# Moving an edge walk's gathers into a ring, and its loads to another engine's queue

## The chip, the cores and the metric

One core of one Trainium2 chip runs the whole program. The metric is the device time of one execution in microseconds, the median of several runs. Engines are named as the profile names them: PE (matrix multiplies; PEld its weight loads), DVE (vector engine), ACT (scalar engine), POOL (GpSimd) and SP (which only issues and signals). A "q" behind an engine's name marks work of its instruction sequencer, such as starting a DMA.

## The reference

A graph attention layer over 200,000 edges sorted by their target, and then a mixture of experts whose gates come from a second, small attention over 131,072 edges. Cut to what matters here:

```python
q, k, v = (x @ Wq + bq), (x @ Wk + bk), (x @ Wv + bv)          # 6250 nodes, 8 heads of 32
logits  = einsum('ehd,ehd->eh', q[dst], k[src]) / sqrt(32)
expv    = exp(logits - segment_max(logits, dst)[dst])
agg     = segment_sum(expv / denom[dst] * v[src], dst)          # softmax over a node's edges
y       = layernorm(x + gelu(agg + x @ Wskip + bskip))
# routing: h = y @ W_gat (16 columns); the same kind of softmax over 131,072 edges and self loops,
# scores -> top 2 of 4 experts -> gates; out = sum_e gate_e * (gelu(y @ W1_e) @ W2_e)
```

## The kernel before, in words

The program runs in stages, each closed by a barrier: tables of the edges (`edge_tables`), a sort of the routing edges, the projections (which store K and V of a node as one row of 512 float32 in `kv_d`, and Q in three bf16 parts in `q3_d`), the **edge walk** (`attend`), the node update, the **routing walk** (`route_experts`, which also runs the experts' matmuls), and the gates.

**The edge walk.** Edges lie in 391 groups (`NG`) of four tiles of 128. The nodes lie in 49 windows of 128. A step handles one group against one window; a group that holds edges of two windows is handled in two steps, so that there are 439 steps (`RUN`). Tables `w_tab` and `g_tab` tell each engine which window and which group a step has; an engine reads them into a register (`load`, line 642). All engines run the same loop: step 0, then 12 passes of 36 steps (`PASS`) in a hardware loop, then 6 more. One step on each engine:

- DVE (`body`, lines 723 to 763): scan of the running maxima (`running`), `tile_max`, scaling of the sums, `m_new`, the window offsets `off` of step s+4 (line 686), `m_fall`, `prod` = K times Q of step s+2 (line 692), `seg_max`, `m_all`, `dl`, `lg` of step s+2 (line 696, row sums of `prod`), `msg` of step s (line 758, V times weights), adding the sums.
- ACT (lines 803 to 812): `fac` (waits for `m_fall`), `square` and `oh` of step s+4 (the one-hot matrix, from `off`), the weights p in `msg` (line 808, waits for `dl`), a copy of the group's node indices into `idx` (line 797), `oh32`, and the copy `ohT` of step s+4 (line 801, waits for PE's transposes).
- PE (lines 860 to 871): reference maxima, the sums of step s-1, the transpose of `lg` of s+2 (line 840), twelve small matmuls for the maxima (lines 847 to 849), the transposes of the one-hot of s+4 (line 825), Q of s+3 (line 833).
- POOL (lines 647 to 662): four indirect DMAs a step, each gathering 128 rows of `kv_d` into one of six `KV` buffers, after `msg` of six steps before has freed it. A group handled in two steps is gathered twice.
- SP (lines 666 to 681): two loads a step, Q's window (line 671) and the reset rows (line 673), seven steps ahead.

**The routing walk** has 128 groups of eight tiles, each gathered once into a ring of 32 groups, in 176 steps. SP watches the gathers: after group n has landed it publishes `tiles`, then reads from `rlast_tab` the step that uses the old group of slot n+1 last, waits for it and raises `used` (lines 1223 to 1229). POOL needs `used` for each group from the 33rd on (line 1216).

Of the kernel before, what the change touches and what calls it, by code (L numbers as in the profile page):

```python
# [17 lines left out]
F32 = mybir.dt.float32  # L18
I32 = mybir.dt.int32
# [23 lines left out]
AHEAD = 4  # L43
LOADS = RUN + LOOP - 1
# [49 lines left out]
def edge_tables(nc, k, src, dst):  # L94

    with ExitStack() as ctx:
# [17 lines left out]
        gstep = sb("gstep", [P, NS], F32)  # L114
        bank = [ctx.enter_context(nc.psum_tensor(f"et{i}", [P, 512], F32)) for i in range(4)]
# [6 lines left out]
        with nc.Block() as block:  # L122
# [29 lines left out]
            def _(v):  # L152
# [41 lines left out]
                d.on(v.tensor_scalar(k.g_tab[:, :], gstep[0:1, :], float(NG - 1), float(G), ALU.min, ALU.mult))  # L194

            @block.tensor
            def _(pe):
# [12 lines left out]
                pe.matmul(bank[3][:, 0:NS], ones[:, :], passed[:, :], start=True, stop=True).then_inc(mm, 1)  # L210

# [379 lines left out]
def attend(nc, k):  # L591
# [4 lines left out]
    with ExitStack() as ctx:  # L596
        sb = lambda n, s, d: ctx.enter_context(nc.sbuf_tensor(n, s, d))
        ps = lambda n, s, d: ctx.enter_context(nc.psum_tensor(n, s, d))
        idx = [sb(f"idx{i}", [P, G], I32) for i in range(LOOP)]
# [17 lines left out]
        KV = [sb(f"KV{i}", [P, G, 2 * D], F32) for i in range(LOOP)]  # L617
# [6 lines left out]
        names = ("idx", "idx_seen", "off", "square", "oh", "turned", "ohT", "q", "prod", "lg", "lgT", "running", "small",  # L624
# [3 lines left out]
        kv_landed = [nc.alloc_semaphore(f"at_kv_landed{i}") for i in range(LOOP)]  # L628
# [4 lines left out]
        def walk(eng, body):  # L633
            body(Step(0, 0), True, True)
            with eng.Fori(0, PASSES) as j:
                for c in range(PASS):
                    body(Step(j * (PASS // LOOP), c + 1), False, c + 1 == PASS)
            for c in range(REST):
                body(Step(PASSES * (PASS // LOOP), c + 1), False, c + 1 == REST)
# [4 lines left out]
        with nc.Block() as block:  # L644
            @block.gpsimd
            def _(pool):
                def gather(s, first):
                    if not first:
                        pool.wait_ge(ok["msg"], s.v - (LOOP - 1))
                    pool.wait_ge(ok["idx"], s.v + 1)  # L650
                    pool.sem_inc(ok["idx_seen"], 1)
                    for t in range(G):
                        pool.indirect_dma_start(out=KV[s.slot][:, t, :], out_offset=None, in_=k.kv_d,  # L653
                                                in_offset=bass.IndirectOffsetOnAxis(ap=idx[s.slot][:, t:t + 1], axis=0)
                                                ).then_inc(kv_landed[s.slot], 16)
                for i in range(LOOP):
                    gather(Step(0, i), True)
                with pool.Fori(1, LOADS // LOOP) as j:
                    for c in range(LOOP):
                        gather(Step(j, c), False)  # L660
                for s in kv_landed:
                    pool.wait_ge(s, 16 * G * (LOADS // LOOP))

            @block.sync
            def _(sp):
                def resets(s, first):
                    if not first:
                        sp.wait_ge(ok["running"], s.v - (LOOP - 1))
                        sp.sem_inc(ok["resets_seen"], 1)
                    w = load(sp, k.w_tab, s, NW - 1)  # L670
                    sp.dma_start(q3[s.slot][:, :], k.q3_d[bass.ds(w * P, P), :]).then_inc(window_landed[s.slot], 16)
                    g = load(sp, k.g_tab, s, NT - G)
                    sp.dma_start(reset[s.slot][:, :], k.reset_d[bass.ds(g, G), :, :].rearrange("t h p -> (t h) p")
                                 ).then_inc(window_landed[s.slot], 16)
                for i in range(LOOP):
                    resets(Step(0, i), True)
                with sp.Fori(1, LOADS // LOOP) as j:
                    for c in range(LOOP):
                        resets(Step(j, c), False)
                for s in window_landed:  # L680
                    sp.wait_ge(s, 32 * (LOADS // LOOP))

            @block.vector
            def _(v):
                def offsets(s, g):
                    v.tensor_scalar(off[s.slot][:, :], k.dst_f[:, bass.ds(g, G)], -1.0, k.wbase[:, bass.ds(s.v, 1)],  # L686
                                    ALU.mult, ALU.add).then_inc(ok["off"], 1)

                def product(s):
                    v.wait_ge(kv_landed[s.slot], (s.turn + 1) * (16 * G))  # L690
                    v.wait_ge(ok["q"], s.v + 1)
                    v.tensor_tensor(prod[:, :, :], KV[s.slot][:, :, 0:D], Q[s.offset % 2][:, :, :], ALU.mult).then_inc(ok["prod"], 1)  # L692

# [10 lines left out]
                def segment_max(s, g):  # L704
# [17 lines left out]

                def body(s, first, last):


                    own = first or s.offset == 1
                    w = load(v, k.w_tab, s, NW - 1) if own else held["w"]
                    w_last = None if first else load(v, k.w_tab, s + (-1), NW - 1) if own else held["w_last"]
# [10 lines left out]
                    if not own:  # L739
                        offsets(s + AHEAD, held["g_ahead"])  # L740
# [3 lines left out]
                    g = load(v, k.g_tab, s + 1, NT - G)  # L744
                    if own:
                        offsets(s + AHEAD, load(v, k.g_tab, s + AHEAD, NT - G))
                    segment_max(s + 1, g)
# [6 lines left out]
                    if more:  # L754
                        held["w"], held["w_last"] = load(v, k.w_tab, s + 1, NW - 1), w
                    v.wait_ge(ok["p"], s.v + 1)
                    m = msg[s.offset % 2]
                    v.tensor_tensor(m[:, :, :, 0:DH], KV[s.slot][:, :, D:2 * D].rearrange("p t (h d) -> p t h d", d=DH),  # L758
                                    bc(m[:, :, :, DH:HW], [P, G, HEADS, DH]), ALU.mult).then_inc(ok["msg"], 1)
                    if more:  # L760
                        held["g_ahead"] = load(v, k.g_tab, s + 1 + AHEAD, NT - G)
# [3 lines left out]
                held = {}  # L765
                for i in range(AHEAD):
                    offsets(Step(0, i), load(v, k.g_tab, Step(0, i), NT - G))
# [5 lines left out]
                segment_max(Step(0, 0), load(v, k.g_tab, Step(0, 0), NT - G))  # L773
# [3 lines left out]
                walk(v, body)  # L777
# [6 lines left out]
            def _(act):  # L784
# [18 lines left out]
                def body(s, first, last):  # L803
# [6 lines left out]
                    index(s + LOOP)  # L810
                    act.copy(oh32[s.offset % 2][:, :, :], oh[s.slot][:, :, :]).then_inc(ok["oh32"], 1)  # L811
                    turn_copy(s + AHEAD)
                for i in range(LOOP):
                    index(Step(0, i))
# [6 lines left out]
            def _(pe):  # L821
# [20 lines left out]
                def maxima(s, g):  # L842

                    pe.wait_ge(ok["seg_max"], s.v + 1)
                    for t in range(G):
                        at = max_ps[:, t * HEADS:(t + 1) * HEADS]
                        pe.matmul(at, k.ones_b[:, :], k.negbig[:, 0:HEADS], start=True, stop=False)
                        pe.matmul(at, oh[s.slot][:, t, :], bc(k.last_b[:, bass.ds(g + t, 1)], [P, HEADS]), start=False, stop=False)
                        m = pe.matmul(at, oh[s.slot][:, t, :], seg_max[:, t, :], start=False, stop=True)
# [289 lines left out]
def route_experts(nc, k):  # L1139
# [3 lines left out]
    with ExitStack() as ctx:  # L1143
# [61 lines left out]
        with nc.Block() as block:  # L1205
# [467 lines left out]
```

## Time and profile before

| | us |
|---|---|
| median of 3 runs (4807.22 to 4808.94) | 4807.64 |
| the profiled execution | 4803.2 |
| its span, first to last instruction | 4801.4 |
| edge walk in it, about | 548 to 2895 |
| routing walk in it, about | 3153 to 4662 |

The profiled execution lies 4.4 us below the median, and its span 1.8 us below its own time. The page gives busy time by engine, the trace gives each instruction's start and duration. A wait is shown as idle time ahead of an instruction together with what ended it; "issue" means that the profile shows nothing that the engine waited for.

### The profile page before, as it was taken

How to read it: one execution, taken by the hardware profiler on the slowest of the kernel's cores; microseconds unless marked ns; L12 is line 12 of the kernel's file. 1: busy time of each engine (PE TensorE's matmuls, PEld its weight loads, DVE VectorE, ACT ScalarE, POOL GpSimd, SP SyncE). 2: the span in 40 equal slices, each digit the busy share in tenths (PEclk: the TensorE clock that was granted, in tenths of full speed). 3: DMA queues.
4: the chain of work that ended last, by engine and by line, in shares of the span. 5: the costliest groups of instructions: out<-in, count | busy, mean ns of one | idle time of the engine just before them, and what ended most of it. 6: DMA issues, size and time to landing. Idle time of an engine off the chain costs nothing. (4 is left out here: it accounts for less than half of the span.)

```text
span 4801.4 us, 105090 instructions
## 1 busy us (share of the span) xinstructions
PE 3452.1 (72%) x26410; PEld 2481.0 (52%) x26411; DVE 3800.2 (79%) x11116; ACT 2247.7 (47%) x5357; POOL 2723.7 (57%) x2821
## 2 busy tenths in 40 slices
PE   0119798988988988989889892268877777776510
PEld 0104476666766766767667672245545444444310
DVE  7867799999999999999999997756655555553348
ACT  0001266666666666666666662135544444442210
POOL 0000377777777777777777770057766666666640
PEclk6559899999999999999999995579998999987755
DMA  2034677877877877778778785311111111111127
GB/s 79 0 120 182 210 245 238 247 238 238 246 239 237 245 237 243 239 238 247 236 237 246 238 247 180 102 23 28 32 27 27 27 27 27 27 27 19 19 48 286
DMA packets 383889, 732.22 MB, mean 153 GB/s; under 512 B 72787, under 2 KB 243163, under 8 KB 383323
## 3 DMA queue, kind: packets, MB, share of 16 engines
q0 software_dynamic: 174848, 476.23, 34.6%
q1 hardware_dynamic: 182490, 223.57, 14.6%
q10 hardware_dynamic: 25984, 25.69, 1.8%
q8 instruction: 254, 4.16, 0.4%
q14 instruction: 313, 2.56, 0.2%
HBM read 637.67 MB, written 87.58 MB: 151 GB/s over the span
## 5 line engine op out<-in xcount | busy, mean ns | idle before, releaser
L653 POOL DMA_INDIRECT KV<-kv_d,idx x1776 | 1739.6, 979 | 1113.3 <-issue 553.4
L1218 POOL DMA_INDIRECT re_src<-src_tab_d,rsrc x1024 | 980.7, 958 | 521.3 <-issue 283.8
L856 PE MATMUL agg_ps<-msg,oh 128*128 128x264 f32 x3512 | 917.5, 405 | 0.0
L856 PEld LDWEIGHTS agg_ps<-msg,oh 128*128 128x128 f32 x3512 | 642.1, 193 | 108.3
L833 PE MATMUL Q<-q,ohT 128*128 128x256 bf16 x5304 | 654.9, 274 | 0.0
L790 ACT ACTIVATE square<-iota_b,off 128x128 bf16<-128x128 bf16 x1772 | 559.5, 386 | 23.2 <-DVE off L686 23.2
L692 DVE TENSOR_TENSOR prod<-KV,Q 128x1024 f32<-128x1024 f32 x441 | 538.3, 1221 | 11.2 <-PE Q L833 2.6
L758 DVE TENSOR_TENSOR msg<-KV,msg 128x1024 f32<-128x1024 f32 x439 | 532.9, 1214 | 13.1 <-ACT msg L808 13.1
L696 DVE TENSOR_REDUCE lg<-prod 128x32 f32<-128x1024 f32 x441 | 533.7, 1210 | 0.1
L833 PEld LDWEIGHTS Q<-q,ohT 128*128 128x128 bf16 x5304 | 500.6, 98 | 53.1
L1424 PE MATMUL ex_y_ps<-ex_w,ex_hid 128*112 128x256 f32 x1792 | 478.9, 414 | 0.0
L1412 PE MATMUL ex_h<-acc,ex_w 128*128 (+1 forms) x896 | 445.3, 625 | 3.6 <-PEq L947 3.6
L801 ACT COPY ohT<-ohT_ps 128x512 bf16<-128x512 bf16 x443 | 259.6, 586 | 337.5 <-PE ohT_ps L825 337.5
L1343 ACT COPY re_ohT<-re_ohT_ps 128x1024 bf16<-128x1024 bf16 x179 | 181.2, 1012 | 392.9 <-PE re_ohT_ps L1386 392.1
L1424 PEld LDWEIGHTS ex_y_ps<-ex_w,ex_hid 128*112 128x112 f32 x1792 | 325.6, 192 | 64.3
L793 ACT ACTIVATE oh<-square,one 128x512 bf16<-128x512 bf16 x443 | 319.7, 722 | 14.4
L805 ACT ACTIVATE fac<-m_fall 128x8 f32<-128x8 f32 x439 | 91.6, 209 | 439.2 <-DVE m_fall L742 438.1
L1258 DVE TENSOR_TENSOR re_e<-re_src,re_dd 128x32 f32<-128x32 f32 x177 | 34.1, 192 | 327.3 <-SPq L1225 285.3
L1403 PE MATMUL re_agg<-re_split,re_oh 128*128 128x60 bf16 x1408 | 74.6, 198 | 280.3 <-DVE sums L1286 279.2
L811 ACT CAST oh<-oh 128x512 f32<-128x512 bf16 x439 | 269.3, 613 | 0.0
L1249 DVE TENSOR_SCALAR re_oh<-iota_b,re_off 128x128 bf16<-128x128 bf16 x1432 | 256.3, 272 | 6.4
L840 PE MATMUL small_ps<-ident,lg 128*32 128x128 f32 x441 | 126.3, 286 | 187.2 <-DVE lg L696 187.2
(253 smaller groups left out, 6061.4 us busy)
## 6 DMA issues: line engine op xcount, KB each, us to landing
q<-q_d SPq DMA_DIRECT2D x444, 192.0 KB
KV<-kv_d,idx POOLq DMA_INDIRECT x1776
y_d<-ex_y ACTq DMA_DIRECT2D x56, 448.0 KB
rg_ye<-y_d SPq DMA_DIRECT2D x7, 3584.0 KB, 11.7
nu_xs<-xs_d SPq DMA_DIRECT2D x7, 2688.0 KB, 11.8
re_src<-src_tab_d,rsrc POOLq DMA_INDIRECT x1024, 2.4
kv_d<-kv SPq DMA_DIRECT2D x49, 256.0 KB, 2.0
xs_d<-xs SPq DMA_DIRECT2D x49, 256.0 KB, 2.2
```

Of the source, the lines that this page charges most:

```text
L653: pool.indirect_dma_start(out=KV[s.slot][:, t, :], out_offset=None, in_=k.kv_d, in_offset=bass.IndirectOffsetOnAxis(ap=idx[s.slot][:, t:t ...
L692: v.tensor_tensor(prod[:, :, :], KV[s.slot][:, :, 0:D], Q[s.offset % 2][:, :, :], ALU.mult).then_inc(ok["prod"], 1)
L696: v.reduce_sum(lg[s.slot][:, :], prod[:, :, :].rearrange("p t (h d) -> p (t h) d", d=DH), AX.X).then_inc(ok["lg"], 1)
L758: v.tensor_tensor(m[:, :, :, 0:DH], KV[s.slot][:, :, D:2 * D].rearrange("p t (h d) -> p t h d", d=DH), bc(m[:, :, :, DH:HW], [P, G, HEADS, ...
L790: q = act.activation(square[:, t, :], k.iota_b[:, :], ACT.Square, bias=off[s.slot][:, t:t + 1])
L793: act.activation(oh[s.slot][:, :, :], square[:, :, :], ACT.Relu, bias=k.one[:, :], scale=-1.0).then_inc(ok["oh"], 1)
L811: act.copy(oh32[s.offset % 2][:, :, :], oh[s.slot][:, :, :]).then_inc(ok["oh32"], 1)
L833: m = pe.matmul(Q[s.offset % 2][:, t, :], ohT[s.slot][:, t, :], q3[s.slot][:, c * D:(c + 1) * D], start=(c == 0), stop=(c == 2))
L856: m = pe.matmul(agg_ps[:, 0:HEADS * HW], oh32[s.offset % 2][:, t, :], msg[s.offset % 2][:, t, :, :].rearrange("p h e -> p (h e)"), start=( ...
L1218: pool.indirect_dma_start(out=gs[:, t % (RING * RG), :], out_offset=None, in_=k.src_tab_d, in_offset=bass.IndirectOffsetOnAxis(ap=k.rsrc[: ...
L1412: m = pe.matmul(h_ps[f % 2][:, 0:UN], k.w1_sb[:, u.at % NE, c, f * P:(f + 1) * P], k.xT[:, bass.ds(u.block, 1), c, half * UN:(half + 1) * ...
L1424: m = pe.matmul(y_ps[w % 2][0:YN, 0:D], hid[u.at % 2][:, f, w * YN:(w + 1) * YN], k.w2_sb[:, u.at % NE, f, :], start=(f == 0), stop=(f == ...
```

## The change

The edge walk gets a ring as the routing walk has: `KV` becomes one tile of eight groups (`KVR`), each group is gathered once, straight with the indices in `src_i`, with at most four groups under way. POOL's loop is written out, and so is SP's: SP now waits for landings, publishes `tiles` and `used`, and no longer issues loads. A new table `last_tab` (one matmul and two DVE operations in `edge_tables`) holds the last step of each group. The two loads that SP issued, and the offsets `off` that DVE computed, are now issued by ACT in `fetch`, at the end of a step's work. DVE takes the ring position of a group from a register (`tiles`), and waits on a value in a register. The maxima use one wide matmul with `negbig` for all four tiles in place of four. In the routing walk SP raises `used` four groups ahead and ahead of its wait for the landing, where before it did so one group ahead and behind it.

```diff
+KVR = 8
+LEAD = 4
 def edge_tables(nc, k, src, dst):
+                v.wait_ge(mm, 3)
+                d.on(v.tensor_tensor(lasts[:, :], steps[0:1, 0:NG], bank[0][0:1, 0:NG], ALU.subtract))
+                v.wait_ge(dve, d.n)
+                d.on(v.tensor_scalar(k.last_tab[:, :], lasts[:, :], float(P + 1), None, ALU.add))
+                pe.matmul(bank[0][:, 0:NG], ones[:, :], below[:, :], start=True, stop=True).then_inc(mm, 1)
 def attend(nc, k):
-        KV = [sb(f"KV{i}", [P, G, 2 * D], F32) for i in range(LOOP)]
+        KV = sb("KV", [P, KVR * G, 2 * D], F32)
             def _(pool):
-                def gather(s, first):
-                    if not first:
-                        pool.wait_ge(ok["msg"], s.v - (LOOP - 1))
-                    pool.wait_ge(ok["idx"], s.v + 1)
...
+                for n in range(NG):
+                    if n >= 4:
+                        pool.wait_ge(kv_landed[n % 4], 16 * G * (n // 4))
+                        pool.sem_inc(ok["ring_seen"], 1)
+                    if n >= KVR:
+                        pool.wait_ge(ok["used"], n - KVR + 1)
+                    for t in range(n * G, (n + 1) * G):
+                        pool.indirect_dma_start(out=KV[:, t % (KVR * G), :], out_offset=None, in_=k.kv_d,
+                                                in_offset=bass.IndirectOffsetOnAxis(ap=k.src_i[:, t:t + 1], axis=0)
+                                                ).then_inc(kv_landed[n % 4], 16)
             def _(sp):
-                def resets(s, first):
...
+                for n in range(NG):
+                    if KVR <= n + LEAD < NG:
+                        old = n + LEAD - KVR
+                        end = sp.value_load(k.last_tab[0:1, old:old + 1], min_val=1, max_val=RUN)
+                        sp.wait_ge(ok["msg"], end)
+                        sp.sem_inc(ok["used"], 1)
+                    sp.wait_ge(kv_landed[n % 4], 16 * G * (n // 4 + 1))
+                    sp.sem_inc(ok["tiles"], G)
             def _(v):
-                def offsets(s, g):
...
+                def tiles(s):
+                    return bass.ds(group(s) & (KVR * G - G), G)
+
                 def product(s):
-                    v.wait_ge(kv_landed[s.slot], (s.turn + 1) * (16 * G))
+                    v.wait_ge(ok["tiles"], group(s) + G)
                     v.wait_ge(ok["q"], s.v + 1)
             def _(act):
-                def index(s):
+                def fetch(s, first):
+                    w = load(act, k.w_tab, s, NW - 1)
+                    if not first:
+                        act.wait_ge(ok["running"], s.v - (LOOP - 1))
+                        act.sem_inc(ok["resets_seen"], 1)
+                    act.dma_start(q3[s.slot][:, :], k.q3_d[bass.ds(w * P, P), :]).then_inc(window_landed[s.slot], 16)
                     g = load(act, k.g_tab, s, NT - G)
-                    act.copy(idx[s.slot][:, :], k.src_i[:, bass.ds(g, G)]).then_inc(ok["idx"], 1)
+                    act.dma_start(reset[s.slot][:, :], k.reset_d[bass.ds(g, G), :, :].rearrange("t h p -> (t h) p")
+                                  ).then_inc(window_landed[s.slot], 16)
+                    act.activation(off[s.slot][:, :], k.dst_f[:, bass.ds(g, G)], ACT.Identity, scale=-1.0,
+                                   bias=k.wbase[:, bass.ds(s.v, 1)]).then_inc(ok["off"], 1)
                     turn_copy(s + AHEAD)
+                    fetch(s + (AHEAD + 1), False)
             def _(pe):
                     pe.wait_ge(ok["seg_max"], s.v + 1)
+                    pe.matmul(max_ps[:, 0:TG], k.ones_b[:, :], k.negbig[:, :], start=True, stop=False)
                     for t in range(G):
-                        pe.matmul(at, k.ones_b[:, :], k.negbig[:, 0:HEADS], start=True, stop=False)
 def route_experts(nc, k):
             def _(sp):
                 for n in range(RNG):
+                    if RING <= n + LEAD < RNG:
+                        old = n + LEAD - RING
+                        end = sp.value_load(k.rlast_tab[0:1, old:old + 1], min_val=1, max_val=RSTEPS)
+                        sp.wait_ge(ok["val"], end)
+                        sp.sem_inc(ok["used"], 1)
                     sp.wait_ge(gathered[n % 4], 16 * RG * (n // 4 + 1))
                     sp.sem_inc(ok["tiles"], RG)
-                    if RING <= n + 1 < RNG:
...
-                        sp.sem_inc(ok["used"], 1)
```

ACT's queue over one step of the edge walk, before. `oh32` appears as the cast into `oh_0`; TENSOR_LOAD, REGISTER_ALU and ISA rows are register work of the sequencer.

```order
L642 ISA
L642 TENSOR_LOAD g_tab
L642 ISA x2
L797 ISA
L797 COPY idx<-src_i 128x4
L811 CAST oh_0<-oh 128x512
L801 COPY ohT<-ohT_ps 128x512 [waits at_turned]
L804 REGISTER_ALU
L805 ACTIVATE fac<-m_fall 128x8 [waits at_m_fall]
```

The same place with the change:

```order
L813 COPY ohT<-ohT_ps 128x512 [waits at_turned]
L651 ISA
L651 TENSOR_LOAD w_tab
L651 ISA x2
L804 ISA [waits at_running]
L804 DMA q_4<-q_d 128x768
L651 REGISTER_ALU
L651 TENSOR_LOAD g_tab
L651 ISA x2
L806 ISA
L806 DMA reset<-reset_d 32x128
```

Behind these rows come the offsets `off` and then the next step's `fac`. Between the copy `ohT` and that `fac`, where ACT had at most one register operation, there now stand two table reads, two DMAs and the offsets; the index copy is gone.

DVE's queue between `m_new` and `prod`, before:

```order
L738 TENSOR_TENSOR m_new<-m_all,tile_max 128x8
L686 ISA
L686 TENSOR_SCALAR off<-dst_f,wbase 128x4
L742 TENSOR_TENSOR m_fall<-m_all,m_new 128x8 [waits at_m_new]
L690 ISA
L692 TENSOR_TENSOR prod<-KV,Q 128x1024 [waits at_q,at_kv_landed0]
```

And with the change:

```order
L750 TENSOR_TENSOR m_new<-m_all,tile_max 128x8
L752 TENSOR_TENSOR m_fall<-m_all,m_new 128x8 [waits at_m_new]
L693 REGISTER_ALU
L694 REGISTER_ALU [waits at_tiles]
L695 REGISTER_ALU [waits at_q]
L695 ISA
L695 TENSOR_TENSOR prod<-KV,Q 128x1024
```

The offsets are gone from DVE, and three register operations have come in behind `m_fall`, ahead of `prod`.

## Rows read from the trace of the kernel before

**Rows 1.** Busy time by stage: us, busy us (count) of PE, PEld, DVE, ACT, POOL, clock, DMA.
```profile
580.00:2895.00 2315.00, 2077.00 (x18409) 1607.33 (x18408) 2244.05 (x5696) 1511.36 (x4382) 1717.35 (x1753) 0.99 0.79 241
3153.00:4662.00 1509.00, 1070.97 (x6922) 690.20 (x6921) 837.58 (x3765) 639.09 (x798) 981.13 (x1025) 0.87 0.16 25
```

**Rows 2.** Timeline, DVE, first pass of 36 steps: start us, duration us, instruction [idle before].
```profile
586.67 1.23 DVE L758 TENSOR_TENSOR msg<-KV,msg 128x1024 f32<-128x1024 f32 x1 [0.93 <-ACT msg L808]
...
766.49 1.22 DVE L758 TENSOR_TENSOR msg<-KV,msg 128x1024 f32<-128x1024 f32 x1
...
776.59 1.23 DVE L758 TENSOR_TENSOR msg<-KV,msg 128x1024 f32<-128x1024 f32 x1 [0.93 <-ACT msg L808]
```

**Rows 3.** Timeline, DVE, one step of the edge walk.
```profile
1501.14 1.21 DVE L758 TENSOR_TENSOR msg<-KV,msg 128x1024 f32<-128x1024 f32 x1
...
1503.37 0.15 DVE L738 TENSOR_TENSOR m_new<-m_all,tile_max 128x8 bf16<-128x8 f32 x1
1503.45 0.24 DVE L686 TENSOR_SCALAR off<-dst_f,wbase 128x4 f32 x1
1503.60 0.15 DVE L742 TENSOR_TENSOR m_fall<-m_all,m_new 128x8 f32<-128x8 bf16 x1
1503.70 1.22 DVE L692 TENSOR_TENSOR prod<-KV,Q 128x1024 f32<-128x1024 f32 x1
...
1505.11 1.21 DVE L696 TENSOR_REDUCE lg<-prod 128x32 f32<-128x1024 f32 x1
1506.24 1.21 DVE L758 TENSOR_TENSOR msg<-KV,msg 128x1024 f32<-128x1024 f32 x1
```

**Rows 4.** Timeline, ACT, the same step.
```profile
1502.32 0.59 ACT L801 COPY ohT<-ohT_ps 128x512 bf16<-128x512 bf16 x1 [0.77 <-PE ohT_ps L825]
1503.79 0.21 ACT L805 ACTIVATE fac<-m_fall 128x8 f32<-128x8 f32 x1 [0.88 <-DVE m_fall L742]
...
1505.82 0.25 ACT L808 ACTIVATE msg<-dl 128x32 f32<-128x32 f32 x1
...
1507.40 0.59 ACT L801 COPY ohT<-ohT_ps 128x512 bf16<-128x512 bf16 x1 [0.76 <-PE ohT_ps L825]
```

**Rows 5.** Timeline, PE, the same step.
```profile
1506.50 0.17 PE L847 MATMUL max_ps<-negbig,ones_b 128*128 128x8 bf16 x1
...
1506.97 0.39 PE L825 MATMUL ohT_ps<-ident_b,oh 128*128 128x128 bf16 x4
```

**Rows 6.** Timeline, SP, the same step: its two DMA starts.
```profile
1503.92 0.34 SPq L671 DMA_DIRECT2D q<-q_d  x1
1505.10 0.34 SPq L673 DMA_DIRECT2D reset<-reset_d  x1
```

**Rows 7.** By line, ACT, routing walk: its DMA starts; ns min/median/max.
```profile
L1358 ACTq DMA_DIRECT2D y_d<-ex_y x56: 323/324/411, 3216.3 to 4607.0; - x56
```

**Rows 8.** Timeline, ACT, 580 to 583.
```profile
579.99 0.59 ACT L801 COPY ohT<-ohT_ps 128x512 bf16<-128x512 bf16 x1
582.42 0.21 ACT L805 ACTIVATE fac<-m_fall 128x8 f32<-128x8 f32 x1 [1.84 <-DVE m_fall L742]
```

**Rows 9.** By line, ACT, 580 to 583: the register operation behind that `fac`.
```profile
L786 ACTq ALU_OP  x1: 35/35/35, 582.4 to 582.4; - x1
```

**Rows 10.** Timeline, DVE, routing walk: two register operations and an address ahead of L1258.
```profile
3314.87 0.35 DVE L1255 TENSOR_REDUCE re_dd<-re_d 128x64 f32<-128x192 f32 x1
3315.56 0.19 DVE L1258 TENSOR_TENSOR re_e<-re_src,re_dd 128x32 f32<-128x32 f32 x1 [0.34 <-DVE re_dd L1255]
```

**Rows 11.** Gathers of the routing walk (L1218) in 300 us: POOL busy (count), clock, DMA.
```profile
3160.00:3460.00 300.00, 227.69 (x238) 0.94 0.18 28
```

**Rows 12.** `val` of the routing walk (L1269), one a step, in 160 us: DVE busy (count), clock, DMA.
```profile
3190.00:3350.00 160.00, 6.45 (x23) 0.96 0.19 29
```

**Rows 13.** By line, those gathers: ns min/median/max, first and last start; what they waited for.
```profile
L1218 POOL DMA_INDIRECT re_src<-src_tab_d,rsrc x1024: 939/947/1328, 3153.6 to 4654.5; - x171
...
  SPq L1229: 237.5, 96
```

More of the change, by code:

```diff
@@ L623, in attend @@
         agg_ps = ps("agg_ps", [P, 512], F32)
-        names = ("idx", "idx_seen", "off", "square", "oh", "turned", "ohT", "q", "prod", "lg", "lgT", "running", "small",
+        names = ("tiles", "used", "ring_seen", "off", "square", "oh", "turned", "ohT", "q", "prod", "lg", "lgT", "running", "small",
                  "seg_max", "max", "tile_max", "m_new", "m_fall", "m_all", "fac", "dl", "p", "msg", "oh32", "agg",
@@ L684, in _, with group @@
             def _(v):
-                def offsets(s, g):
-                    v.tensor_scalar(off[s.slot][:, :], k.dst_f[:, bass.ds(g, G)], -1.0, k.wbase[:, bass.ds(s.v, 1)],
-                                    ALU.mult, ALU.add).then_inc(ok["off"], 1)
+                groups = {}
+                def group(s):
+                    if s.offset not in groups:
+                        groups[s.offset] = load(v, k.g_tab, s, NT - G)
+                    return groups[s.offset]
+                def tiles(s):
+                    return bass.ds(group(s) & (KVR * G - G), G)
                 def product(s):
-                    v.wait_ge(kv_landed[s.slot], (s.turn + 1) * (16 * G))
+                    v.wait_ge(ok["tiles"], group(s) + G)
                     v.wait_ge(ok["q"], s.v + 1)
-                    v.tensor_tensor(prod[:, :, :], KV[s.slot][:, :, 0:D], Q[s.offset % 2][:, :, :], ALU.mult).then_inc(ok["prod"], 1)
+                    v.tensor_tensor(prod[:, :, :], KV[:, tiles(s), 0:D], Q[s.offset % 2][:, :, :], ALU.mult).then_inc(ok["prod"], 1)
                 def logits(s):
@@ L721, in add_sums, with window, enter @@
                     v.tensor_tensor(sums(w), sums(w), agg_ps[:, 0:HEADS * HW].rearrange("p (h e) -> p h e", e=HW), ALU.add).then_inc(ok["acc"], 1)
+                windows = {}
+                def window(s):
+                    if s.offset not in windows:
+                        windows[s.offset] = load(v, k.w_tab, s, NW - 1)
+                    return windows[s.offset]
+                def enter():
+                    groups.clear()
+                    windows.clear()
                 def body(s, first, last):
-                    own = first or s.offset == 1
-                    w = load(v, k.w_tab, s, NW - 1) if own else held["w"]
-                    w_last = None if first else load(v, k.w_tab, s + (-1), NW - 1) if own else held["w_last"]
+                    w = window(s)
+                    w_last = None if first else window(s + (-1))
                     m_all = k.m_all[:, bass.ds(w, 1), :].rearrange("p a h -> p (a h)")
@@ L776, in _ @@
                 v.wait_ge(ok["cleared"], 1)
-                walk(v, body)
+                walk(v, body, enter)
                 end = Step((RUN - 1) // LOOP, 0)
```

66 lines of the change are left out of this document (17 added, 49 removed).

## The prediction

> **What bounds the kernel now.** I read the busy time by stage first. Two stages matter, and they have different limits. In the edge walk DVE is busy for 2244 of 2315 us, POOL for 1717; in the routing walk no engine reaches three quarters, and POOL, with 981 of 1509 us, does nothing but gather [rows 1].
>
> Then the timelines. In the edge walk DVE's `msg` marks a step: 35 steps of the first pass take from 586.67 to 766.49, 5.14 us each; the step across a pass's start takes 10.10 [rows 2]. Inside a step DVE goes from one instruction to the next: `lg` starts 1.41 us after the 1.22 us `prod` did, and `msg` 1.13 after `lg` [rows 3]. ACT is no bound but has little room: in one step it waits 0.77 us for PE's transposes and 0.88 for `m_fall` [rows 4]. So gathering a group once relieves POOL, which is not what the edge walk waits for; I count nothing for it.
>
> In the routing walk POOL is the bound. A first gather starts at 3153.6, the last of 1024 at 4654.5, and POOL waited 237.5 us in 96 pieces for line 1229, where SP raises `used` [rows 13]. These are the 96 groups behind the first 32: SP raises `used` for group n+1 only behind the landing of group n, so POOL cannot issue a group while the one before is under way. In the first 300 us, when the ring still has room, 238 gathers are issued, 1.26 us each [rows 11].
>
> **The change, part by part.**
>
> *Routing walk, the release of the ring.* Raised four groups ahead and in front of the wait for a landing, `used` is there before POOL asks for it: the step it stands for lies some 28 groups back. POOL then goes on as in its first 300 us: 1023 gathers by 1.26 us are 1289 us, and the last starts near 4443 instead of 4654, 211 us sooner. Late next is the walk itself: while gathers were ahead of it, 23 steps took 160 us, 6.96 us each [rows 12], so 176 steps need some 1225 us. That is below 1289, though not by much, and pass starts will sometimes make the walk late. I take **-205** (bounds -211 and -170).
>
> *ACT's turn.* Here is the cost. `fetch` stands between the copy `ohT` of one step and `fac` of the next. SP needs 1.18 us from one DMA start to the next, with a table read, addresses and the start of 0.34 in it [rows 6]; on ACT a DMA start takes 0.32 [rows 7], so the pitch should be the same. Two of them and `off` (0.1 to 0.2 us of a small ACT instruction) are 2.5 us from the copy to `fac`, where there are now 1.47, of which 0.88 is a wait [rows 4]. ACT's sequencer cannot do this ahead of time, during its wait for PE: at 582.42 `fac` starts after waiting 1.84 us, and the plain register operation behind it runs at 582.4, not right behind the copy of 579.99 [rows 8, 9]. What stands behind a waiting instruction waits too.
>
> What is queued behind the 2.5 us, and who waits? The weights p, and for them DVE's `msg`. Take the loop from the end of one `lg`:
> - `lg` ends at 1506.32, the copy starts at 1507.40: 1.08 us [rows 3, 4]. The twelve small matmuls from 1506.50 to 1506.97 [rows 5] become nine: -0.12. So 0.96.
> - copy to `fac`: 2.50.
> - `fac` to the end of p: 1503.79 to 1506.07, 2.28 [rows 4]; one register operation more: 2.30.
> - p to `msg`: 0.17 in this step [rows 3, 4], with an address now computed behind the wait; 0.13.
> - `msg` to the end of the next `lg`: 1501.14 to 1506.32, 5.18 [rows 3], plus 0.25 (next part): 5.43.
>
> These are 11.32 us. The loop runs from `lg` in one step to `msg` in the next and on to the `lg` after that: it spans two steps. So a step cannot be shorter than **5.66 us**; DVE then waits for p in each. Against 5.14 that is +0.52, and over 425 steps (438 intervals less 13 pass starts) **+222**. An error of 0.2 us in the sum of the loop is 42 us; bounds +150 and +300.
>
> *DVE.* Taking away `off` frees little: `prod` now starts 0.33 behind the start of `m_new`, with `off` and `m_fall` overlapped between [rows 3]. Without `off`, `m_fall` must wait for the end of `m_new` (0.15 and some 0.03), and behind it come three register operations and an address that wait with it. The routing walk shows two and an address: L1258 starts 0.34 behind the end of L1255 [rows 10]. With a third, at some 0.09, `prod` comes 0.58 behind `m_new`: the +0.25 used above. On its own it would give steps of 5.35 to 5.39.
>
> *Pass starts.* Registers are read anew, up to 1 us more; but `off` is no longer late there, and the 0.93 us wait for p [rows 2] goes. Zero, bounds -13 and +13.
>
> *Start of the walk.* ACT issues five pairs, 5 by 2.36 = 11.8 us [rows 6], before its first one-hot, in place of six index copies that it made there. **+7** (0 to 12). The new table: **+2** (0 to 4), by two small operations of the kind of `m_new` and one matmul, each with a wait.
>
> *At nothing:* SP's new work (SP has nothing else to do, and the steps it waits for are done a step earlier), POOL's waits on landings (a group is asked for six steps before its use), fewer gathers. If that cover were gone, `prod` would wait for `tiles`.
>
> **A rule against this reading.** The register operation at 582.4 stood still while `fac` waited [rows 8, 9]. The Trainium skill (Perfetto Trace Analysis, section "DVE / Act Engine Instruction") says otherwise: the sequencer pushes an instruction into a wait queue, and is free for the next one before its semaphores are satisfied. By that rule ACT would read its tables and start its DMAs while the copy still waits for PE. The loop would then lose some 1.7 of its 11.32 us, and DVE's own steps would be the longer. The trace speaks against it; it is the first rival.
>
> **The rivals.**
> 1. *ACT's loads are hidden; DVE's registers bound the step.* If the sequencer runs ahead of the waiting copy, a step takes DVE's 5.35: +0.21 by 425 is +89, and 89 + 7 + 2 - 205 = -107, so 4701. For it: ACT is busy for only two thirds of the stage [rows 1]. Against it: rows 8 and 9. It decides where the loop of 11.32 is under 10.7.
> 2. *Both are hidden.* The register operations too run beside other work, and without `off` a step takes some 5.06: -34, so 4578. Against it: L1258 visibly waits [rows 10].
> 3. *Slower still, by PE's clock.* The granted clock is 0.99 in the edge walk, where PE is busy for 90% of the time, and 0.87 in the routing walk, where it is busy for 71% [rows 1]. PE works 2077 / 439 = 4.7 us in a step; with steps of 5.66 it is busy for 83%. Should a tenth of the steps meet the lower level of 1.2 GHz, each would lose between nothing and the 3.8 us by which twice 4.7 exceeds 5.66; with 1.5 (an estimate) they add 64 us: 4898. It decides if the clock of the stage falls below 0.95.
> 4. *The release brings less.* If the walk's own pace, not POOL, ends the routing walk with lost time at each pass start, only 120 of the 205 are gained: 4919.
>
> **How the numbers follow.** -205 + 222 + 7 + 2 = +26. Against the profiled execution of 4803.2 that is 4829; the median lies 4.4 above it, so **4834**. My chances: 0.68 for this case, between 4785 and 4890; 0.16 for the first rival; 0.04 for the second; 0.06 for the third; 0.06 for the fourth. Range **4700 to 4905**: it takes in the first rival's centre, and leaves out the second and the tails. About 0.2%, or 10 us, is what can be told from no change here. The forecast case lies 26 us above the old time with some 30 us of spread: of its 0.68, 0.48 is slower, 0.12 within 0.2%, 0.08 faster. With the rivals: slower 0.60, same 0.12, faster 0.28. The sign is thus less sure than the two terms: a gain and a loss of some 200 us each nearly cancel.
>
> **What would show it.** In the routing walk: line 1229's successor no longer among POOL's waits, the last gather some 1290 us behind the first. In the edge walk: ACT's two DMA starts 1.2 us apart between the copy `ohT` and `fac`, no idle time of ACT ahead of `fac`, DVE idle for about 0.3 us ahead of each `msg` with ACT's p as releaser, and `prod` starting 0.58 behind `m_new`. I am wrong if DVE does not wait for p (then the first rival), if `m_new` to `prod` stays near 0.33 (the second), if the clock of the stage falls (the third), or if POOL still waits for SP (the fourth).

## The result: slower by 2.4%

| | before | after |
|---|---|---|
| median, us (lowest to highest) | 4808.29 (4801.28 to 4810.37) | 4923.02 (4916.04 to 4926.44) |
| ratio, 95% interval | | 1.0238 (1.0227 to 1.0249) |
| profiled execution / its span | 4803.2 / 4801.4 | 4929.4 / 4927.5 |

The forecast was 4834, at most 4905. The sign was right, and the time lies 89 us above the forecast and 18 above the range.

The trace splits it. From the first `msg` to the last the edge walk took 2313.2 us before and 2641.4 after; the routing walk's gathers, first start to last, 1500.9 and 1291.4; the first `msg` comes 8.1 later. 328.2 - 209.5 + 8.1 is 126.8, and the profiled executions differ by 126.2. (The medians differ by 114.7: neither profiled execution is among the eight runs of its median, and after's lies 6 above it, before's 5 below.)

Busy time by stage, after (columns as in [rows 1]): first the edge walk, then the routing walk.

```profile
588.00:3229.00 2641.00, 2105.20 (x17083) 1600.83 (x17082) 2278.33 (x5255) 1552.84 (x4380) 1452.13 (x1534) 0.98 0.65 190
3488.00:4787.00 1299.00, 986.82 (x6918) 636.34 (x6916) 842.38 (x3761) 639.04 (x797) 980.55 (x1024) 0.94 0.19 29
```

The routing walk does the same POOL work (981 us) in 210 us less. In the edge walk POOL is relieved (1452 us, not 1717), DVE's work hardly changes (2278, not 2244), and the stage is 326 us longer: DVE now waits. First `msg` and `prod` in the kernel before (busy us, mean ns; then the us that DVE stood idle ahead of them, and what ended most of it):

```profile
L692 DVE TENSOR_TENSOR prod<-KV,Q 128x1024 f32<-128x1024 f32 x441 | 538.3, 1221 | 11.2 <-PE Q L833 2.6
L758 DVE TENSOR_TENSOR msg<-KV,msg 128x1024 f32<-128x1024 f32 x439 | 532.9, 1214 | 13.1 <-ACT msg L808 13.1
```

And DVE's waits over the edge walk after (us in total, times, longest):

```profile
DVE msg L765 <- ACT msg L820: 201.0, 359, 4.1
DVE prod L695 <- issue: 95.5, 429, 0.9
DVE running L705 <- issue: 38.7, 11, 4.1
```

Two new waits: `msg` for ACT's p, and `prod` for DVE's own register operations ("issue"). The third, ahead of `running` at the pass starts, is as it was (42.7 before). This is one step of DVE; it answers to [rows 3]:

```profile
1500.71 1.23 DVE L765 TENSOR_TENSOR msg<-KV,msg 128x1024 f32<-128x1024 f32 x1 [0.48 <-ACT msg L820]
...
1502.94 0.15 DVE L750 TENSOR_TENSOR m_new<-m_all,tile_max 128x8 bf16<-128x8 f32 x1
1503.12 0.17 DVE L752 TENSOR_TENSOR m_fall<-m_all,m_new 128x8 f32<-128x8 bf16 x1
1503.49 1.22 DVE L695 TENSOR_TENSOR prod<-KV,Q 128x1024 f32<-128x1024 f32 x1 [0.20 <-issue]
...
1504.95 1.21 DVE L699 TENSOR_REDUCE lg<-prod 128x32 f32<-128x1024 f32 x1
1506.42 1.23 DVE L765 TENSOR_TENSOR msg<-KV,msg 128x1024 f32<-128x1024 f32 x1 [0.26 <-ACT msg L820]
```

And ACT in the same step, which answers to [rows 4, 6]: between the copy `ohT` and `fac` two DMA starts, 1.11 us apart, and `off`, where there was a wait of 0.88.

```profile
1501.33 0.59 ACT L813 COPY ohT<-ohT_ps 128x512 bf16<-128x512 bf16 x1 [0.28 <-PE ohT_ps L837]
1502.17 0.35 ACTq L804 DMA_DIRECT2D q<-q_d  x1
1503.28 0.34 ACTq L806 DMA_DIRECT2D reset<-reset_d  x1
1503.77 0.30 ACT L808 ACTIVATE off<-dst_f,wbase 128x4 f32 x1 [1.85 <-issue]
1503.97 0.19 ACT L817 ACTIVATE fac<-m_fall 128x8 f32<-128x8 f32 x1
...
1506.04 0.24 ACT L820 ACTIVATE msg<-dl 128x32 f32<-128x32 f32 x1
...
1507.23 0.59 ACT L813 COPY ohT<-ohT_ps 128x512 bf16<-128x512 bf16 x1 [0.48 <-PE ohT_ps L837]
```

In the routing walk POOL's gathers (by line: ns min/median/max, first and last start) wait for SP no more; [rows 13] had 237.5 us in 96 waits there:

```profile
L1230 POOL DMA_INDIRECT re_src<-src_tab_d,rsrc x1024: 940/947/1370, 3488.2 to 4779.6; - x171
...
  issue: 312.0, 1024
```

### The profile page after: what moved, and what is told of

It reads as the page before. It is cut to its first block and busy times, and to the rows that moved or that the text cites. A ratio compares the mean times of both kernels' runs of the same rounds, so it can differ in the third digit from the quotient of the medians.

```text
span 4927.5 us, 100853 instructions
## 1 busy us (share of the span) xinstructions
PE 3403.3 (69%) x25092; PEld 2426.2 (49%) x25093; DVE 3841.9 (78%) x10675; ACT 2290.9 (46%) x5356; POOL 2465.8 (50%) x2609
## 5 line engine op out<-in xcount | busy, mean ns | idle before, releaser
L663 POOL DMA_INDIRECT KV<-kv_d,src_i x1564 | 1481.5, 947 | 1659.5 <-issue 870.5
L808 ACT ACTIVATE off<-dst_f,wbase 128x4 f32 x444 | 132.0, 297 | 855.1 <-issue 735.4
L1437 PE MATMUL ex_y_ps<-ex_w,ex_hid 128*112 128x256 f32 x1792 | 440.0, 389 | 0.0
L1425 PE MATMUL ex_h<-acc,ex_w 128*128 (+1 forms) x896 | 409.1, 581 | 3.6 <-PEq L959 3.6
L1437 PEld LDWEIGHTS ex_y_ps<-ex_w,ex_hid 128*112 128x112 f32 x1792 | 301.9, 178 | 53.5
L875 PE MATMUL small_ps<-m_new,ohT 128*128 128x8 bf16 x1756 | 112.2, 170 | 244.3 <-DVE m_new L750 241.6
L852 PEld LDWEIGHTS small_ps<-ident,lg 128*32 128x32 f32 x441 | 41.7, 95 | 462.8 <-DVE lg L699 462.3
```

Of the source, the lines that this page charges most:

```text
L663: pool.indirect_dma_start(out=KV[:, t % (KVR * G), :], out_offset=None, in_=k.kv_d, in_offset=bass.IndirectOffsetOnAxis(ap=k.src_i[:, t:t ...
L1425: m = pe.matmul(h_ps[f % 2][:, 0:UN], k.w1_sb[:, u.at % NE, c, f * P:(f + 1) * P], k.xT[:, bass.ds(u.block, 1), c, half * UN:(half + 1) * ...
L1437: m = pe.matmul(y_ps[w % 2][0:YN, 0:D], hid[u.at % 2][:, f, w * YN:(w + 1) * YN], k.w2_sb[:, u.at % NE, f, :], start=(f == 0), stop=(f == ...
```

## The experiments

The theory after the result was that of the prediction: the loop `lg` - copy `ohT` - fetch - `fac` - p - `msg` - next `lg` spans two steps, so a step takes half of it. Rivals: DVE's register operations or the ring set the step; ACT's whole occupancy does; the gain in the routing walk has another source.

All times are medians in us, with the ratio to the kernel before run beside them. "Step" is the mean distance of two `msg` starts inside passes (427 of them), "pass start" that of the 11 across a pass's start. The names e1 to e11 are used in the text below.

| kernel | time | ratio (95%) | step | pass start |
|---|---|---|---|---|
| before | 4808.3 | 1 | 5.143 | 10.65 |
| after | 4923.0 | 1.0238 (1.0227 to 1.0249) | 5.855 | 12.85 |
| e1, release alone | 4601.9 | 0.9570 (0.9554 to 0.9586) | 5.148 | 10.67 |
| e2, after, fetch ahead of the copy | 4696.0 | 0.9770 (0.9753 to 0.9786) | 5.353 | 10.97 |
| e3, after, one read more behind fetch | 4992.7 | 1.0385 (1.0368 to 1.0402) | 6.068 | 10.58 |
| e4, after, registers early | 4903.9 | 1.0205 (1.0188 to 1.0222) | 5.776 | 12.92 |
| e5, before, loads on ACT alone | 4970.9 | 1.0338 (1.0320 to 1.0355) | 5.490 | 10.68 |
| e6, e2 and e4 together | 4645.3 | 0.9660 (0.9644 to 0.9676) | 5.210 | 11.50 |
| e7, after, the read ahead of the copy | 4899.1 | 1.0188 (1.0171 to 1.0205) | 5.863 | 10.13 |
| e8, after, narrow negbig | 4930.1 | 1.0248 (1.0231 to 1.0265) | 5.858 | 12.89 |
| e9, e1 and `off` on ACT | 4572.0 | 0.9508 (0.9492 to 0.9524) | 5.117 | 9.06 |
| e10, after, 3 reads once | 4900.8 | 1.0186 (1.0169 to 1.0203) | 5.853 | 10.22 |
| e11, after, 9 reads once | 4903.1 | 1.0195 (1.0178 to 1.0212) | 5.856 | 10.37 |

**e1: the release alone.**

```diff
 (routing walk, SP, in the kernel before)
+    if RING <= n + LEAD < RNG:  ... wait_ge(ok["val"], end); sem_inc(ok["used"], 1)
     sp.wait_ge(gathered[n % 4], ...); sp.sem_inc(ok["tiles"], RG)
-    if RING <= n + 1 < RNG:     ... wait_ge(ok["val"], end); sem_inc(ok["used"], 1)
```

> The kernel before with the routing walk's release of the changed kernel and nothing else (LEAD = 4, the slot handed back ahead of the wait for the landed group). The theory is that this part stands alone: the routing walk's gathers took 1500.9 us from the first to the last before and 1291.4 after, so 4808 - 209 = 4599 us (4590 to 4608), with the edge walk's steps left at 5.14 us. The rival: part of the 209 came from something else in the change (the edge walk's ring, SP's queue left without loads), and the release alone brings some 120, which gives 4688 us.

4601.9, 206 less than before. The gathers took 1296.5 us, and SP is gone from what they waited for:

```profile
L1219 POOL DMA_INDIRECT re_src<-src_tab_d,rsrc x1024: 940/944/1367, 3160.7 to 4457.2; - x171
its engine sat idle before it (us, times) until:
  issue: 311.9, 1024
```

The whole gain of the change is in this part, and it needs nothing of the rest.

**e2: the fetch moved ahead of the copy.**

```diff
-    turn_copy(s + AHEAD)
     fetch(s + (AHEAD + 1), False)
+    turn_copy(s + AHEAD)
```

> The changed kernel with one line moved: ScalarE issues a step's loads (fetch) before it copies ohT, not after. Nothing is removed. Theory (the two-step loop lg - ohT copy - fetch - fac - p - msg sets the step): the loads' 2.2 us leave the stretch from the ohT copy to fac, partly under the cast to oh32, the loop falls under the engines' own work, and the step falls from 5.83 to what VectorE needs alone, 5.39 (5.14 + 0.25) to 5.45 (5.71 less its 0.26 of waiting for p): 427 steps by -0.41 = -175, 4748 us (4735 to 4765). Rival (VectorE's longer register chain ahead of prod, or ring tiles that land late, sets the step): order on ScalarE is of no consequence, 4923 us. A third: ScalarE's own occupancy is the bound and nothing is hidden, 4923 as well.

4696.0: 227 us less than after, for one line's place. ACT does all it did, and now waits for `m_fall` again ahead of `fac`:

```profile
1508.94 0.60 ACT L822 CAST oh<-oh 128x512 f32<-128x512 bf16 x1
1509.32 0.35 ACTq L804 DMA_DIRECT2D q<-q_d  x1
1510.44 0.34 ACTq L806 DMA_DIRECT2D reset<-reset_d  x1
1510.92 0.30 ACT L808 ACTIVATE off<-dst_f,wbase 128x4 f32 x1 [1.38 <-issue]
1511.12 0.56 ACT L813 COPY ohT<-ohT_ps 128x512 bf16<-128x512 bf16 x1
1512.09 0.21 ACT L817 ACTIVATE fac<-m_fall 128x8 f32<-128x8 f32 x1 [0.40 <-DVE m_fall L752]
```

DVE's waits over its edge walk: p has gone from 359 waits to 5, the registers ahead of `prod` stay.

```profile
DVE prod L695 <- issue: 77.1, 337, 0.9
...
DVE msg L765 <- ACT msg L820: 6.8, 5, 2.0
```

So the ring does not set the step of the changed kernel; the place of the fetch does. (The fetch now begins beside ACT's cast, so this run alone does not rule out ACT's whole occupancy; see e7.) The expectation was 52 us too high, in two pieces. DVE alone needs 5.353 us, not 5.39 to 5.45: before's 5.143 and 0.21 of registers. And the pass starts got 1.9 us shorter each. ACT's second pause there, of which e10 tells, is still seen but smaller (ahead of `square` 14.3 us over the walk, in after 27.4); why was not tried. 427 by -0.502 and 11 by -1.88 are -235 us, against -227 measured.

**e3 and e7: one more table read, behind the fetch and ahead of the copy.**

```diff
     turn_copy(s + AHEAD)
     fetch(s + (AHEAD + 1), False)
+    load(act, k.w_tab, s, NW - 1)        (e3; in e7 it stands ahead of turn_copy)
```

> The changed kernel with one more table read on ScalarE behind each fetch, its value unused: 0.62 us by the reads in the trace (1501.333 to 1501.954). Theory (a loop over two steps): half of it per step, 427 by 0.31 = +132, 5055 us (5040 to 5070). If the loop closed in one step, the whole 0.62: +265, 5188 us. If VectorE or the ring set the step, ScalarE's 0.26 to 0.48 us of idle time a step would take most of it: +0.1 to +0.35 a step at most and without the alternation, 4923 to 5070 us, told apart by the idle time of msg ahead of which VectorE waits for p: by the theory it rises from 0.21 to about 0.5, by the rival it stays.

> The changed kernel with the same unused table read as in the run with the second read, now ahead of the ohT copy rather than behind the fetch. Theory (what counts is where it stands: ahead of the copy it runs under the cast to oh32 and ScalarE's 0.28 to 0.48 us of waiting for PE): 0, 4923 us (4913 to 4935), against +70 behind the fetch. Rival (ScalarE's whole occupancy counts, wherever it is added): +70, 4993 us.

Behind the fetch the step grew by 0.213 us; ahead of the copy by 0.008. The place counts, not the work. By itself e7 does not show that ACT has room, since its sequencer made the read beside `oh`, ahead of the cast. But an engine that was full would not wait, and in the changed kernel ACT's copy waits for PE, whose transposes of the one-hot stand behind that of `lg` in its queue, in 342 steps:

```profile
ACT ohT L813 <- PE ohT_ps L837: 168.4, 342, 2.3
```

So ACT's occupancy as a rival is out. e3's time was expected at 5055 and came to 4992.7. One reason is in ACT's rows: the read begins beside `off`, and of its 0.62 us only 0.34 lengthens the way from the copy to `fac` (2.65 to 2.99 in the median).

```profile
1500.91 0.58 ACT L813 COPY ohT<-ohT_ps 128x512 bf16<-128x512 bf16 x1 [0.56 <-PE ohT_ps L838]
...
1503.34 0.30 ACT L808 ACTIVATE off<-dst_f,wbase 128x4 f32 x1 [1.84 <-issue]
1503.98 0.21 ACT L817 ACTIVATE fac<-m_fall 128x8 f32<-128x8 f32 x1 [0.34 <-issue]
```

Half of 0.34 is 0.17 of the 0.213 us; some 0.025 of the other 0.04 lies in links where no read stands (the end of `lg` to the copy 1.11 for 1.09, `fac` to the end of p 2.34 for 2.31), and why these grew the runs don't settle. The other reason: the pass starts fell to 10.58. 427 by 0.213 less 11 by 2.27 is +66, and +70 was measured. e7 came out 24 us below after instead of equal, by its pass starts (11 by -2.72 is -30; its steps add 4).

**e4 and e6: the register operations early, in after and in e2.**

```diff
-    v.wait_ge(ok["tiles"], group(s) + G)         (both worked out between m_fall and prod)
-    KV[:, bass.ds(group(s) & (KVR * G - G), G), 0:D]
+    v.wait_ge(ok["tiles"], ends[s.offset])       (both registers are written
+    KV[:, bass.ds(rows[s.offset], G), 0:D]        behind msg, three steps ahead)
```

> The changed kernel with VectorE's two register operations on the group's number (the count to wait for and the ring row) worked out three steps ahead, right behind msg's issue, rather than between m_fall and prod: 2 by 0.088 us leave the stretch from m_new to prod (0.55 to about 0.38). Theory (they stand in the two-step loop once): 427 by -0.088 = -37, 4886 us (4875 to 4897). Rival (VectorE alone sets the step): the whole of it, 427 by -0.175 = -75, 4848 us. If ring tiles set it: 4923 us.

> The changed kernel with the loads ahead of the ohT copy and the two register operations worked out early, both at once. With the loads early the step was 5.353 us and VectorE waited 0.02 us for p, so VectorE alone sets it; theory: then the 0.175 us count whole and not by half, 427 by -0.175 = -75, 4696 - 75 = 4621 us (4610 to 4640), where the same edit in the changed kernel itself brought 19. Rival (register operations bring the same 19 in both): 4677 us.

The edit brings `prod` nearer to `m_new`, from 0.55 us to 0.40 in this step:

```profile
1507.60 0.15 DVE L766 TENSOR_TENSOR m_new<-m_all,tile_max 128x8 bf16<-128x8 f32 x1
1507.79 0.17 DVE L768 TENSOR_TENSOR m_fall<-m_all,m_new 128x8 f32<-128x8 bf16 x1
1508.00 1.22 DVE L709 TENSOR_TENSOR prod<-KV,Q 128x1024 f32<-128x1024 f32 x1
```

With the fetch late the step fell by 0.079, with the fetch early by 0.143, and there the mean from `m_fall` to `prod` fell by just that (0.374 to 0.230, pass starts left out). So the same edit counts by half inside the loop and whole where DVE sets the step, as expected. The sizes came out smaller than expected (-19 and -51 us, for -37 and -75), mostly because the 0.175 us of register work shortened the way by 0.15. e4's steps would give -34, and the profiled executions of after and e4 do differ by 32 (spans of 4927.5 and 4895.8); the medians show -19. Even with both repairs the changed kernel stays 43 us behind the release alone (4645.3 and 4601.9): no run shows that the ring gains anything in the edge walk. The ring with the loads left on SP was not run.

**e5: the loads on ACT, and nothing else, in the kernel before.**

In words:

```diff
-    SP's walk resets(s): waits for running, reads w and g, starts q3 and reset
+    fetch(s + (AHEAD + 1), False)     behind turn_copy on ACT: the same, without off
```

> The kernel before with one part of the change alone: the loads of q3 and reset move from SP's queue to ScalarE, behind the ohT copy; the slots for K and V, the offsets on VectorE and the routing release stay as they were. Theory (two-step loop through ScalarE): from the changed kernel's loop of 11.62 us the 0.25 of register work on VectorE and the 0.30 of the offsets go, 11.07 us, a step of 5.54, up to 5.65 with the scatter that the run with the early registers showed (5.776 less half of 0.25): 427 steps by +0.40 to +0.51 = +170 to +218, and 0 to 24 for the pass starts: about 5000 us (4978 to 5050). Rival (the ring and its register work made the edge walk slower, the loads lie beside other work): 4808 us.

4970.9: 163 above before, 7 below the range expected (427 by 0.347 are 148, the first `msg` comes 10 later, the pass starts are unchanged). DVE waits for p in 263 steps, 137.8 us in all. The copy to `fac` is 2.28 us here:

```profile
1506.55 0.58 ACT L797 COPY ohT<-ohT_ps 128x512 bf16<-128x512 bf16 x1
1507.39 0.34 ACTq L786 DMA_DIRECT2D q<-q_d  x1
1508.44 0.34 ACTq L788 DMA_DIRECT2D reset<-reset_d  x1
1508.83 0.21 ACT L801 ACTIVATE fac<-m_fall 128x8 f32<-128x8 f32 x1 [1.70 <-DVE m_fall L728]
```

The label behind `fac` is misleading: `m_fall` came last of the semaphores, but ACT was busy with its sequencer until 1508.78, the end of the second DMA start. This alone makes the kernel slower, with the ring and its registers absent.

**e8: the small matmuls back.**

```diff
-    pe.matmul(max_ps[:, 0:TG], k.ones_b, k.negbig, ...)              (once)
+    pe.matmul(at, k.ones_b, k.negbig[:, 0:HEADS], ...)               (in each of the 4 tiles)
```

> The changed kernel with the four small matmuls of negbig per step, as in the kernel before, rather than the one wide. Prediction's assumption: three small matmuls stand in the stretch from lg to the ohT copy, 3 by some 0.03 us, half of it per step: +0.045 by 427 = +19, 4942 us. What the two traces suggest (lg's transpose to the first transpose of oh took 0.594 us with twelve small matmuls and 0.590 with nine): 0, 4923 us (4915 to 4931), with that distance at 0.59 to 0.60.

4930.1 beside 4923.0, with intervals that overlap; the step is the same within 0.003 us. From the transpose of `lg` to the first of `oh` PE takes 0.59 us with twelve matmuls between (first pair, e8) and with nine (second pair, after):

```profile
1511.62 0.28 PE L852 MATMUL small_ps<-ident,lg 128*32 128x128 f32 x1 [0.62 <-DVE lg L699]
...
1512.21 0.40 PE L837 MATMUL ohT_ps<-ident_b,oh 128*128 128x128 bf16 x4
```

```profile
1506.21 0.28 PE L852 MATMUL small_ps<-ident,lg 128*32 128x128 f32 x1 [0.66 <-DVE lg L699]
...
1506.80 0.39 PE L837 MATMUL ohT_ps<-ident_b,oh 128*128 128x128 bf16 x4
```

**e10 and e11: three and nine table reads, once, ahead of the walk.**

```diff
+    for i in range(3):                   (e11: 9)
+        load(act, k.w_tab, Step(0, 0), NW - 1)
     walk(act, body)
```

> The changed kernel with three unused table reads on ScalarE, once, ahead of the walk: nothing in a step changes, the instructions of a pass only lie some 15 places further on. Open: the starts of the passes grew from 10.65 to 12.85 us, and each shows a second pause of ScalarE of 2.0 us right behind fac; it was absent there in the two runs that had a read more per step (10.58 and 10.13 us). Theory (the pause belongs to where the pass's instructions lie, not to what they do): here or in the run with nine reads the pause leaves fac, the starts fall to 10 to 11 us, 11 by -2 to -2.8 = -22 to -31, up to 2 us for the reads themselves, 4893 to 4903 us, steps at 5.83 to 5.86. Rival (the pause comes from the loads that ScalarE issues at the end of the pass): starts at 12.85 in both, 4923 to 4925 us.

> As the run with three reads, with nine (some 45 places, up to 6 us for the reads themselves). Theory: starts at 10 to 11 us in this run or in the other, 4893 to 4907 us; rival: 12.85 us in both, 4923 to 4929 us.

Nothing in a pass changes, yet each pass start is 2.5 us shorter and the kernel 20 us faster. ACT at a pass's start, in after and then in e10: behind `fac` after has a second pause of 2.34 us, for which nothing is waited.

```profile
1022.63 0.30 ACT L808 ACTIVATE off<-dst_f,wbase 128x4 f32 x1 [1.86 <-issue]
1026.96 0.21 ACT L817 ACTIVATE fac<-m_fall 128x8 f32<-128x8 f32 x1 [4.04 <-issue]
1029.51 1.28 ACT L794 ACTIVATE square<-iota_b,off 128x128 bf16<-128x128 bf16 x4 [2.34 <-issue]
```

```profile
1017.82 0.30 ACT L808 ACTIVATE off<-dst_f,wbase 128x4 f32 x1 [1.83 <-issue]
1021.55 0.21 ACT L817 ACTIVATE fac<-m_fall 128x8 f32<-128x8 f32 x1 [3.44 <-DVE m_fall L752]
1021.71 1.28 ACT L794 ACTIVATE square<-iota_b,off 128x128 bf16<-128x128 bf16 x4
```

So the longer pass starts of the changed kernel belong to where its instructions lie, not to what they do. What ACT does in the pause no trace shows.

**e9: what beats both kernels.** The release, and `off` moved to ACT, where it uses the read that the index copy makes anyway; the loads stay on SP.

```diff
 (e1)  def index(s):  g = load(act, ...); act.copy(idx ...)
+          act.activation(off[s.slot], k.dst_f[:, bass.ds(g, G)], Identity, scale=-1.0, bias=k.wbase ...)
-      offsets(...) on VectorE, and its read of g_tab behind msg
```

> The kernel before with the routing release (4602 us alone) and with the offsets moved from VectorE to ScalarE, where they use the table read that index already makes, so that no read is added there; SP keeps the loads and the six slots for K and V stay. Theory (VectorE sets the step of the edge walk, ScalarE waits 0.77 us for PE ahead of the ohT copy and 0.88 behind it): the offsets' 0.05 to 0.10 us leave VectorE's step and are hidden on ScalarE, 427 by -0.05 to -0.10 = -21 to -43, 4570 us (4558 to 4585). Rival (PE's Q comes last then, as in the steps of 5.24 to 5.29 us): 4602 us.

4572.0, 30 us below e1, as expected in sum but not in kind, so the agreement is luck: the steps gave only 13 of it (427 by 0.031), the pass starts 18 (11 by 1.61). DVE waits for p nowhere; what is left is the pass starts. At one of them DVE's sequencer shows nothing for 4.3 us behind the loop's branch (1139.3 to 1143.6), and then reads its registers for 1.6, until `running`:

```profile
DVE running L699 <- issue: 42.2, 11, 4.5
DVE prod L689 <- PE Q L824: 8.3, 11, 1.5
```

## Why the prediction was right in kind and short in size

**The release: right.** -205 was forecast, -209.5 stands in the trace and -206 was measured alone (e1). The rival by which it brings only 120 is out.

**The loop: right in its way, 0.32 us short in its sum.** These are its links, as medians over the walk of the changed kernel:

| link | predicted | measured |
|---|---|---|
| end of `lg` to the copy `ohT` | 0.96 | 1.09 |
| copy to `fac` | 2.50 | 2.65 |
| `fac` to the end of p | 2.30 | 2.31 |
| p to `msg` | 0.13 | 0.14 |
| `msg` to the end of the next `lg` | 5.43 | 5.45 |
| sum | 11.32 | 11.64 |
| half: the step | 5.66 | 5.82 (median step 5.83, mean 5.86) |

That half of the measured sum is the measured step proves nothing: the links lead from one `lg` to the next but one, so they add up to two steps whatever sets the pace (before: 10.20, half 5.10). What shows the loop is that DVE waits for p in 359 steps and the copy for PE in 342, that edits inside it count by about half (e4, e3) and one outside it hardly at all (e7), and the steps themselves. Behind the pass start at 1453.0 they are 5.38, 6.24, 5.45, 6.17, 5.76 and 5.95 us: one makes up for the other. Off the pass starts (from the fourth step of each pass on) eight in ten single steps lie between 5.53 and 6.18, and eight in ten sums of two neighbours between 11.61 and 11.91. The standard deviation is 0.23 for one step and 0.12 for two; before, where a step says little of the next, it is 0.07 and 0.09.

The failed step is the sizing of the loop's first two links, 0.13 and 0.15 of the 0.32. In the first, 0.12 us was taken off for three matmuls fewer; e8 shows that they save nothing. In the second, the fetch was priced at 2.5 us and measured 2.65; `off` takes 0.30 of it, where 0.1 to 0.2 was assumed (from the end of the second DMA start to `fac` are 0.34 in the median, and 0.05 in e5, which has no `off`), and the rest 2.35. The prediction had said that 0.2 us in the sum cost 42; 0.32 cost 68, and the long steps, which the table's medians leave out (mean 5.855, half the sum 5.82), 15 more: 427 by 0.712 is +304 in place of +222, just outside the bound of +300 that was given.

**Pass starts: wrong.** Zero was forecast, bounds 13 either way; it is 11 by 2.20 = +24, and e10 and e11 show that it hangs on the place of the code.

**The walk's start and the table:** +9 forecast, +8.1 measured. In all -209.5 + 304 + 24 + 8 = +126.5, for the 126.2 between the profiled executions. Of the 89 us that the forecast missed, the loop is 82 and the pass starts 24; the release and the start take 5 off. The last 11 or so are the place of the profiled executions about their medians: the forecast added 4.4, and after's median lies 6.4 below.

**DVE's registers: right.** 0.33 to 0.58 us was forecast from `m_new` to `prod`; the medians are 0.34 and 0.55. "On its own 5.35 to 5.39" is e2's 5.353.

**The rivals.** The first, that ACT's sequencer runs ahead of the waiting copy, is out. In the step above the copy waited for PE until 1501.33, and the first register operation of the fetch runs at 1501.3, the table read 0.1 us later. So it is in all 438 steps with a fetch behind a copy: the read never starts before the copy, and follows its start by 0.07 us in the median. (By line, ACT, 1501.2 to 1502.5:)

```profile
L651 ACTq FUSED_REGOPS  x2: 37/94/152, 1501.3 to 1501.7; - x2
L651 ACTq TENSOR_LOAD <-w_tab x1: 282/282/282, 1501.4 to 1501.4; - x1
```

The Trainium skill (Perfetto Trace Analysis, section "DVE / Act Engine Instruction") has the sequencer free for the next instruction before the waiting one's semaphores are satisfied; in this kernel the fetch's register work did not start before the copy did. The step that this rival named, 5.35, came about only when the fetch was moved ahead of the wait by hand (e2). Both hidden: out as well, since `prod` comes 0.55 behind `m_new`, before 0.34. PE's clock: the edge walk's granted clock is 0.98, near the upper level of 2.4 GHz, against 0.99 before, and the link that runs through PE, from `lg` to the copy, is 1.09 for 1.08; the loss is not there.

What was left out of the prediction altogether is the cheap way to keep the change: its own loop shows that the fetch costs only where it stands between the copy and `fac`.

## What to carry to other kernels

On ACT a DMA start cost its whole sequencer time (address, table read, start: 1.1 us) in the engine's order, and did not run ahead of a waiting instruction. So put it ahead of a wait that the engine has anyway, not behind the last one of a loop; moved by one line, the two of them cost 227 us less here. When a loop spans several steps, add up what its links will be, divide by the steps, and let an edit inside it count by that share; look for steps that make up for each other as the sign of such a loop, but do not credit fewer small instructions until a row shows that they were what took the time. Measure each part of a combined change alone: here one part was worth -206 us and another +163.

## What the runs showed of the hardware

- **Code has a place.** ACT paused a second time at each start of a pass (2.34 us in the step shown) and not when three table reads (nine entries of the trace) stood ahead of the loop: 12.85 us against 10.22 and 10.37 per pass start, 20 us of the whole. The Trainium skill (Advanced Engine Details and Errata, section "ISA Cache") tells of an instruction cache of two lines of 256 instructions. That agrees with a pause that moves with the code's position, but no run here measured a line, or shows what fills the pause.
- **Three small matmuls fewer saved nothing** (0.59 us with twelve and with nine). In the steps shown of e8 and of after, the matmuls with `last_b` (L860), one a tile, start 0.08, 0.13 and 0.12 us apart in both; what sets that pace was not tried.
- **The DMA start on ACT** took 0.343 us in the median of the 444 of `reset` (as on SP in [rows 6]) and 1.75 at most; that of `q` took 0.349. The read of a table entry into a register took 0.28 us, and with its register operations 0.62.
